# Two attention layers and two feed-forwards on one core: the second feed-forward product of a group is moved into the next pipeline step

## The chip, the core and the metric

The program runs on one core of a Trainium2 chip. The metric is the device time of one execution in microseconds (us): the median of three runs, and beside it one execution taken by the hardware profiler, whose trace the text reads. Engines: PE is TensorE (PEld its weight loads), DVE is VectorE, ACT is ScalarE, POOL is GpSimd, SP is SyncE, which here only sends DMAs.

## The reference

`x` and `ctx_2048` hold 32 batches of 64 rows of 256 numbers, 2048 rows in all. Four residual blocks follow one another:

```
x = x + L0_xattn(layernorm(x), ctx)   # linear attention: relu features of 64 per head, k' v summed, q' (k' v)
x = x + L0_ffn(layernorm(x))          # rms norm * gamma, 8-bit rows, ternary w1 (256 -> 1024), gelu,
                                      # 8-bit rows again, ternary w2 (1024 -> 256)
x = x + L1_xattn(layernorm(x), ctx)   # softmax attention, 16 heads, q, k, v and probabilities on integer grids
x = x + L1_ffn(layernorm(x))          # four experts, silu(gate) * up, down
```

Only the first three lines matter here: the first layer's attention and feed-forward, and the making of the second layer's queries, keys and values.

## The kernel before, in words

The kernel has three parts. `weights` prepares constants. `front` does the first two blocks and makes the queries (`qT`), keys (`kT`) and values (`v1T`) of the second attention. `attention_and_experts` does the rest. The change lies in `front` alone, and the attention starts only when `front` has ended.

`front` cuts the 2048 rows into 16 tiles of 128 rows and works on groups of two tiles, so there are G = 8 groups. It is a software pipeline of ten steps, 0 to 9. Step l does three stages for three groups: stage l for group l (context turned and multiplied, first layer's keys, values and queries, its linear attention, second layer's keys and values), stage a for group a = l - 1 (output projection, norm, first feed-forward product, gelu, 8-bit hidden rows), stage b for group b = l - 2 (norm of the second layer, its query projection, queries on their grid). A group is "live" when its index is between 0 and 7; steps 2 to 7 have all three stages, step 8 has a and b, step 9 has b alone. Steps 3 to 6 are a hardware loop.

Each engine has its own queue and runs its part of a step in the order in which the function `step` of that engine writes it. Engines wait for one another through semaphores; `due(engine, semaphore, n)` is a wait for the value n. Nothing is reordered across a wait on the same engine.

The names that the change and the text use, with the lines under which the profile shows them:

- PE: `turned_product` (L494) gives k0 (bank PAIR0), v1 (bank PAIR0 + 1) and, with yT, q0 (bank TURN). `turn32` (L486) transposes: oT is the attention output of group a (source `y`), yT the normalised rows of group l (source `y` too), rT those of group b (source `z`), and the context of the next group at the end of a step. `row_product` (L502) is wo (output projection of a) and q1 (query projection of b). `values_and_keys` (L537) is called for the two tiles of group l (vk0, vk1). Then come `key_features` (L544), the query features (L653), `hidden` (L576, first feed-forward product), `key_values` (L555), `attend` (L567). w2 is the second feed-forward product (L684): for each tile eight matmuls of 128x256, from the transposed hidden rows `hqT`.
- ACT: evacuates k0 (L741), oT (L746), yT (L750), rT (L757), q0 (L762); `hidden` is gelu (L728), `attended` copies the attention out of PSUM (L713), `scaled` is the first half of the hidden rows' rounding (L733), `context_out` copies the turned context to `ctxT` (L718).
- DVE: `moments` (L816, L820), `normed` (L824), x1 (L937, residual after the attention), v1's evacuation (L945), x2 (L1075, residual after the feed-forward, which waits for w2), `hidden_integers` (L891, writes `hq`), the division of the attention output (L1063 to L1069, writes `y`).
- POOL: the inverse deviations (L1098, L1108, L1120 and `power`, L1089), two bias additions, and the splitting of keys into three parts (last at L1152).
- SP: DMA transposes (L441) of `zq`, of the queries `qn` into `qT`, of the keys `k3` into `kT`, of `hq` into `hqT`, and the context load (L447).
- At the end of the front, `value_integers` (DVE, L908 and L912) rounds the values, `values_turned` (PE, L589) transposes them, and ACT copies them out (L806).

The PSUM banks are TURN 0, OUT 1, PAIR0 2 and 3, PAIR1 4 and 5, HIDDEN 6 and 7.

In the kernel before, PE ends step l with w2 of group a, and so with the wait for the transposed hidden rows that were made at the end of the same step:

```python
                    for i in range(TPG):
                        due(pe, h_turned[i], 16 * a.n + 16)
                        for c in range(FC):
                            last = pe.matmul(bank(OUT)[:, D * i:D * i + D], hqT[:, i, c, :], keep["w2T"][:, c, :],
                                             start=(c == 0), stop=(c == FC - 1))
                        last.then_inc(w2_mm, 1)
```

Of the kernel before, what the change touches and what calls it, by code (L numbers as in the profile page):

```python
# [39 lines left out]
TPG = 2  # L40
# [241 lines left out]
def front(nc, whole, tensors, bank, bank16, both, keep, v1T, qT, x_rows, ctx_rows, w1, w2, gamma, wq1, bq1, bp):  # L282
# [4 lines left out]
    with ExitStack() as stack:  # L287
# [102 lines left out]
        TURN, OUT, PAIR0, PAIR1, HIDDEN = 0, 1, 2, 4, 6  # L390
# [38 lines left out]
        def _(sp):  # L429
# [13 lines left out]
            for l in range(G + 2):  # L443
# [10 lines left out]
                if 0 <= b:  # L454
                    sp.wait_ge(qn_made, b + 1)
                    for i in range(TPG):
                        turned(qT[:, :, TPG * b + i, :].bitcast(U16), qn[:, i].rearrange("p h q -> p (h q)"),
                               q_turned[i])
                if l < G:
                    sp.wait_ge(k3_made, l + 1)  # L460
                    for i in range(TPG):
                        c = GR * l + P * i
                        turned(keep["kT"][:, :, c:c + P].bitcast(U16), k3[:, i].rearrange("p h q -> p (h q)"),
                               k3_turned[i])
                if 0 <= a < G:
# [15 lines left out]
        def _(pe):  # L481
# [111 lines left out]
            def step(l, a, b):  # L593
# [5 lines left out]
                if a.live:  # L599

                    due(pe, o_made, a.n + 1)
                    if l.live:
                        due(pe, x2_made, TPG * a.n)
                    turn32(bank(OUT if l.live else TURN), y, o_turned)
                if l.live:

                    due(pe, on_evac, 2 * TPG * l.n - 2)
                    turned_product(bank(PAIR0 + 1), keep["wkv"][:, :, D:2 * D], ctxT, v1_mm)
                if a.live:

                    due(pe, o_evac, a.n + 1)
                    due(pe, x2_made, TPG * a.n)
                    row_product(bank(OUT), yT, w0T[:, WO], wo_mm)
                if l.live:

                    due(pe, y_made, TPG * l.n + TPG)
                    turn32(bank(TURN), y, y_turned)
                if b.live:

                    due(pe, r_made, TPG * b.n + TPG)  # L620
                    due(pe, gelu, TPG * b.n + TPG)
                    turn32(bank(HIDDEN), z, r_turned)
                if l.live:
                    due(pe, on_evac, 2 * TPG * l.n)
                    for i in range(TPG):
                        values_and_keys(l, i)
# [5 lines left out]
                if b.live:  # L632

                    due(pe, r_evac, b.n + 1)
                    row_product(bank(HIDDEN + 1), rT, keep["w1q"], q1_mm)
# [42 lines left out]
                if a.live:  # L678

                    due(pe, x1_made, a.n + 1)  # L680
                    for i in range(TPG):
                        due(pe, h_turned[i], 16 * a.n + 16)
                        for c in range(FC):
                            last = pe.matmul(bank(OUT)[:, D * i:D * i + D], hqT[:, i, c, :], keep["w2T"][:, c, :],  # L684
                                             start=(c == 0), stop=(c == FC - 1))
                        last.then_inc(w2_mm, 1)
# [7 lines left out]
        def _(act):  # L694
# [41 lines left out]
            def step(l, a, b):  # L736
# [6 lines left out]
                if a.live:  # L743
                    due(act, q0_mm, a.n + 1)
                    due(act, o_turned, a.n + 1)
                    act.copy(both_chunks(yT), bank(OUT if l.live else TURN)).then_inc(o_evac, 1)  # L746
# [54 lines left out]
                if a.live:  # L801
                    if not l.live:
# [10 lines left out]
        def _(dve):  # L813
# [49 lines left out]
            def queries_out(b):  # L863
                due(dve, q1_mm, b.n + 1)
                dve.tensor_tensor(q1[:, :, :].rearrange("p (i h) e -> p i (h e)", i=TPG),
                                  bank(HIDDEN + 1).rearrange("p (i d) -> p i d", i=TPG),
# [47 lines left out]
            def step(l, a, b):  # L914
                if b.live:
                    due(dve, x2_made, TPG * b.n + TPG)
                    dve.nop(nofuse=True)
                    moments(b.n, NORM_Q, q_stat, q_aggr)
# [13 lines left out]
                if first(a):  # L932
                    weights_made(1)
                if a.live:
# [6 lines left out]
                    moments(a.n, NORM_F, f_stat, f_aggr)  # L941
                if l.live:
                    due(dve, v1_mm, l.n + 1)
                    for c in range(KC):
                        dve.tensor_scalar(v1T[:, c, bass.ds(GR * l.n, GR)], bank(PAIR0 + 1)[:, c * GR:c * GR + GR],  # L945
                                          keep["bv1"][:, c:c + 1], None, ALU.add).then_inc(v1_evac, 1)
# [124 lines left out]
                if a.live:  # L1071
                    due(dve, hs_step, 4 * (TPG * a.n + TPG))
                    due(dve, w2_mm, TPG * a.n + TPG)
                    for i in range(TPG):
                        dve.scalar_tensor_tensor(out=x_tile(a.n, i), in0=bank(OUT)[:, D * i:D * i + D],  # L1075
                                                 scalar=hs[:, SCALE, i:i + 1], in1=x_tile(a.n, i),
                                                 op0=ALU.mult, op1=ALU.add).then_inc(x2_made, 1)
# [8 lines left out]
        def _(pool):  # L1086
# [7 lines left out]
            def step(l, a, b):  # L1094
                if b.live:
                    due(pool, q_aggr, TPG * b.n + TPG)
                    pool.nop(nofuse=True)
                    pool.tensor_scalar(var_q[:, :], variance(NORM_Q), LN_EPS, None, ALU.add).then_inc(q_var, 1)  # L1098
                    due(pool, q_var, b.n + 1)
# [606 lines left out]
```

## Time and profile before

| what | value |
|---|---|
| time, median of three runs (lowest to highest) | 1078.78 us (1077.97 to 1079.05) |
| the profiled execution: its own time | 1079.89 us |
| its span in the trace | 1078.2 us |
| mean granted clock of PE over the span, of full speed | 0.87 |
| busy share of the span: PE, DVE, ACT, POOL | 72%, 83%, 67%, 60% |

The 1.7 us between the span and the time of the profiled execution lie around the program. The busy shares are means over three parts of the kernel with different limits, so the rows below are taken by stretch: the steps of the front lie between about 5 and 370 us, the attention and the experts behind that. A timeline row gives start, duration, engine, line, operation, what is written and read, and the count of merged instructions; behind it, in brackets, the time that the engine was idle before it and what ended the wait. The granted clock (PEclk) is a share of 2.4 GHz: 1.00 is that level and 0.50 is 1.2 GHz.

### The profile page before, as it was taken

How to read it: one execution, taken by the hardware profiler on the slowest of the kernel's cores; microseconds unless marked ns; L12 is line 12 of the kernel's file. 1: busy time of each engine (PE TensorE's matmuls, PEld its weight loads, DVE VectorE, ACT ScalarE, POOL GpSimd, SP SyncE). 2: the span in 40 equal slices, each digit the busy share in tenths (PEclk: the TensorE clock that was granted, in tenths of full speed). 3: DMA queues.
4: the chain of work that ended last, by engine and by line, in shares of the span. 5: the costliest groups of instructions: out<-in, count | busy, mean ns of one | idle time of the engine just before them, and what ended most of it. 6: DMA issues, size and time to landing. Idle time of an engine off the chain costs nothing.

```text
span 1078.2 us, 21294 instructions
## 1 busy us (share of the span) xinstructions
PE 779.1 (72%) x7031; PEld 494.5 (46%) x7125; DVE 894.7 (83%) x1654; ACT 717.4 (67%) x774; POOL 645.5 (60%) x637
## 2 busy tenths in 40 slices
PE   6989878987963366766766666667666766667798
PEld 5868667766752123333333323333233333334697
DVE  5858668667757399999999999999999999998343
ACT  2564235235323199989998989998998898997120
POOL 4313122122210069888988988988988898898200
PEclk9999889889876688789888998988998888887799
DMA  8131232133032477676556656656656665655600
GB/s 271 33 54 29 51 69 43 34 68 61 8 58 45 114 151 123 109 119 123 115 110 117 123 109 119 119 107 117 125 111 116 117 117 107 119 114 109 78 40 40
DMA packets 358214, 102.29 MB, mean 95 GB/s; under 512 B 345606, under 2 KB 356124, under 8 KB 358172
## 3 DMA queue, kind: packets, MB, share of 16 engines
q1 hardware_dynamic: 357968, 101.76, 48.0%
q8 instruction: 21, 0.34, 0.1%
q14 instruction: 21, 0.17, 0.0%
q10 hardware_dynamic: 204, 0.02, 0.0%
HBM read 12.34 MB, written 2.10 MB: 13 GB/s over the span
## 4 chain that ended last, share of the span: by engine, by line
DVE 29%; issue 28%; PE 7%; DVEq 1%; DMA 0%; POOL 0%; SPq 0%; POOLq 0%; ACT 0%
DVE s_score L1599 17%; DVE s_score L1607 11%; PE ps L1287 2%; PE ps L1246 1%; PE ps L1550 1%; PE ps L1297 1%; PE ps L1573 1%; PE ps L1271 0%; DVE qT L1387 0%; DVE qT L1373 0%; DVEq L1597 0%; DMA qT<-x_all 0%; DVE s_stats L1377 0%; POOL s_rstd L1430 0%; DVE s_rz L1614 0%
## 5 line engine op out<-in xcount | busy, mean ns | idle before, releaser
L1646 ACT ACTIVATE s_prob<-s_score,s_bias,sq_tile 128x2048 uint8<-128x2048 f32 x256 | 535.9, 2094 | 61.8 <-POOL s_bias L1664 57.5
L1673 POOL TENSOR_SCALAR s_pT<-v1T 128x2048 bf16<-128x2048 uint8 x256 | 486.1, 1899 | 22.2 <-PE ps L1573 0.9
L1550 PE MATMUL ps<-kT,v1T 128*128 128x512 bf16 x938 | 340.3, 444 | 217.4 <-DVE s_score L1607 191.1
L1607 DVE TENSOR_SCALAR_CACHE_REDUCE s_score<-ps,s_smax 128x1024 f32<-128x1024 f32 x256 | 327.9, 1281 | 0.7 <-PE ps L1550 0.7
L1599 DVE TENSOR_SCALAR_CACHE_REDUCE s_score<-ps 128x1024 f32<-128x1024 f32 x256 | 312.4, 1221 | 10.7 <-PE ps L1550 10.6
L1550 PEld LDWEIGHTS ps<-kT,v1T 128*128 128x128 bf16 x1024 | 62.9, 99 | 361.2 <-DVE s_score L1607 343.1
L1573 PEld LDWEIGHTS ps<-w,s_pT 128*128 128x128 bf16 x4096 | 148.8, 100 | 85.7 <-issue 38.7
L1573 PE MATMUL ps<-w,s_pT 128*128 128x16 bf16 x4096 | 145.4, 171 | 3.7 <-POOL s_pT L1673 3.7
L1664 POOL TENSOR_SCALAR s_bias<-s_smax,sq_tile 128x1 f32<-128x1 f32 x256 | 67.8, 265 | 56.8 <-DVE s_score L1607 34.9
L1098 POOL TENSOR_SCALAR f_var_q<-f_mv 128x2 f32<-128x2 f32 x8 | 1.8, 223 | 136.5 <-DVE f_mv L820 136.5
L684 PE MATMUL ps<-w,f_hqT 128*128 128x256 bf16 x128 | 28.3, 413 | 45.6 <-DMA f_hqT<-f_hq 45.6
L1144 POOL TENSOR_SCALAR f_k<-f_k 128x512 bf16<-128x512 f32 x8 | 4.9, 618 | 77.7 <-DVE f_k L1003 77.7
L1646 ACT ACTIVATION_READ_ACCUMULATOR s_prob<-s_score,s_bias,sq_tile 128x1 f32 x256 | 47.7, 187 | 0.0
L741 ACT ACTIVATE f_k0T<-ps,cols 128x256 f32<-128x256 f32 x16 | 6.7, 471 | 57.7 <-PE ps L494 57.7
L684 PEld LDWEIGHTS ps<-w,f_hqT 128*128 128x128 bf16 x128 | 17.7, 143 | 55.1 <-issue 47.9
L1075 DVE SCALAR_TENSOR_TENSOR x_all<-ps,f_hs,x_all 128x256 f32<-128x256 f32 (+1 forms) x16 | 7.0, 479 | 42.9 <-PE ps L684 42.9
L494 PE MATMUL ps<-f_ctxT,early 128*128 128x256 f32 x128 | 36.9, 442 | 1.0 <-ACT f_ctxT L718 1.0
L762 ACT ACTIVATE f_q0T<-ps,cols 128x256 f32<-128x256 f32 x16 | 6.7, 472 | 42.9 <-PE ps L494 42.9
L1373 DVE TENSOR_TENSOR qT<-ps,qT 128x1024 f32<-128x1024 f32 (+1 forms) x4 | 4.9, 1225 | 34.6 <-PE ps L1246 25.3
L1287 PE MATMUL ps<-qT,gu 128*128 128x128 f32 x256 | 32.1, 288 | 0.8 <-ACT qT L1345 0.8
L1287 PEld LDWEIGHTS ps<-qT,gu 128*128 128x128 f32 x256 | 32.0, 205 | 1.4 <-issue 1.1
L1427 POOL TENSOR_SCALAR s_veps<-s_mv 128x4 f32<-128x4 f32 x4 | 0.9, 231 | 50.9 <-DVE s_mv L1381 48.4
(162 smaller groups left out, 1109.7 us busy)
## 6 DMA issues: line engine op xcount, KB each, us to landing
v1T<-qT SPq DMA_DIRECT2D x32, 128.0 KB, 2.9
v1T<-s_prob SPq DMA_TRANSPOSE x256, 3.1
ctx<-in_ctx SPq DMA_DIRECT2D x8, 256.0 KB, 3.0
qT<-in_L_ffn_w SPq DMA_DIRECT2D x2, 1024.0 KB, 6.8
gu<-in_L_ffn_gate_up_proj SPq DMA_DIRECT2D x4, 512.0 KB, 6.0
qT<-x_all SPq DMA_DIRECT2D x16, 128.0 KB, 5.6
out<-qT SPq DMA_DIRECT2D x4, 512.0 KB, 2.8
x_all<-in_x SPq DMA_DIRECT2D x1, 1792.0 KB, 12.1
```

The lines of the kernel that those rows point to most:

```text
L494: last = pe.matmul(dst[:, oc * GR:oc * GR + GR], w[:, c, oc * P:oc * P + P], src[:, c, :], start=(c == 0), stop=(c == KC - 1))
L684: last = pe.matmul(bank(OUT)[:, D * i:D * i + D], hqT[:, i, c, :], keep["w2T"][:, c, :], start=(c == 0), stop=(c == FC - 1))
L1246: last = pe.matmul(self.both(self.OUT)[:, D * i:D * i + D], self.oT[:, c, :].rearrange("p (r e) -> p e r", e=E)[:, i, :], self.keep["wp"][ ...
L1287: last = pe.matmul(self.both((self.GATE, self.UP)[part])[:, cols], self.keep["gu"][:, c, e, n:n + P], self.yT[:, c, e * P:e * P + P], star ...
L1297: last = pe.matmul(self.both(self.GATE)[:, D * i:D * i + D], self.inter[:, i, ic, :], self.keep["dn"][:, i, ic, :], start=(ic == 0), stop= ...
L1550: last = pe.matmul(bank((SA[at.k % 2], SB)[half] + n), q_tile[:, at.slot(), at.head() // 2, at.head() % 2, :], keep["kT"][:, at.head() // ...
L1573: last = pe.matmul(bank(O_BANK + v.slot())[:, cols], pT[:, v.k % NV, n, :], keep["v_int"][:, n, cols], start=(n == 0), stop=(n == KB - 1))
L1599: dve.tensor_scalar(score[:, n, 0:HALF], both(SA[at.k % 2]), 1.0, None, ALU.mult, ALU.max, accum_out=smax[:, n, 0:1]).then_inc(max_a, 1)
L1607: dve.tensor_scalar(score[:, n, HALF:ROWS], both(SB), 1.0, smax[:, n, 0:1], ALU.mult, ALU.max, accum_out=smax[:, n, 1:2]).then_inc(max_b, 1)
L1646: act.activation(prob[:, at.k % NP, :], score[:, n, :], ACT.Exp, bias=bias[:, n:n + 1], scale=sq_tile[:, at.slot(), 0, at.head():at.head() ...
L1664: pool.tensor_scalar(bias[:, at.k % NS:at.k % NS + 1], smax[:, at.k % NS, 1:2], sq_tile[:, at.slot(), 1, at.head():at.head() + 1], LN_UNSI ...
L1673: pool.tensor_scalar(pT[:, v.k % NV, :, :].rearrange("p (w j) q -> p w j q", j=2), words[:, v.k % NW, :].bitcast(U8).rearrange("p (w q j) ...
```

## The change

w2 of a group leaves the end of stage a and becomes the head of stage b, one step later. In PE's order of a step it stands behind k0, v1 and oT and ahead of wo. It writes bank SECOND (7) and no longer OUT. v1 moves ahead of oT. vk1 moves behind rT, and q1 of group b writes bank SECOND too and waits for x2. On DVE x2 and the moments of stage b move from the head of the step to behind v1's evacuation; the normalisation of stage b moves behind x1 and the moments of stage a. The second `hidden_integers` moves behind the division of the attention output. On ACT `attended(l, 1)` changes places with `scaled(a, 1)`. On POOL the inverse deviation of group l goes ahead of that of group b. On SP the keys' transposes go ahead of the queries'. At the end of the front, the values are turned ahead of the last w2, and ACT copies them in step 9. Nothing is computed that was not computed before, and no instruction is added or removed.

```diff
-        TURN, OUT, PAIR0, PAIR1, HIDDEN = 0, 1, 2, 4, 6
+        TURN, OUT, PAIR0, PAIR1, HIDDEN, SECOND = 0, 1, 2, 4, 6, 7
 # SP
-                if 0 <= b:
-                    sp.wait_ge(qn_made, b + 1)
-                    for i in range(TPG):
-                        turned(qT[:, :, TPG * b + i, :].bitcast(U16), qn[:, i].rearrange("p h q -> p (h q)"),
-                               q_turned[i])
                 if l < G:
                     sp.wait_ge(k3_made, l + 1)
...
+                if 0 <= b:
+                    sp.wait_ge(qn_made, b + 1)
...
 # PE
                     turned_product(bank(PAIR0), w0T[:, WK], ctxT, k0_mm)
-                if a.live:
-
-                    due(pe, o_made, a.n + 1)
-                    if l.live:
-                        due(pe, x2_made, TPG * a.n)
-                    turn32(bank(OUT if l.live else TURN), y, o_turned)
-                if l.live:
-
                     due(pe, on_evac, 2 * TPG * l.n - 2)
                     turned_product(bank(PAIR0 + 1), keep["wkv"][:, :, D:2 * D], ctxT, v1_mm)
                 if a.live:
 
+                    due(pe, o_made, a.n + 1)
+                    due(pe, x1_made, a.n)
+                    turn32(bank(OUT), y, o_turned)
+                if b.live:
+
+                    due(pe, gelu, TPG * b.n + TPG)
+                    for i in range(TPG):
+                        due(pe, h_turned[i], 16 * b.n + 16)
+                        for c in range(FC):
+                            last = pe.matmul(bank(SECOND)[:, D * i:D * i + D], hqT[:, i, c, :], keep["w2T"][:, c, :],
+                                             start=(c == 0), stop=(c == FC - 1))
+                        last.then_inc(w2_mm, 1)
+                if a.live:
+
                     due(pe, o_evac, a.n + 1)
-                    due(pe, x2_made, TPG * a.n)
                     row_product(bank(OUT), yT, w0T[:, WO], wo_mm)
                 if l.live:
 
                     due(pe, y_made, TPG * l.n + TPG)
                     turn32(bank(TURN), y, y_turned)
+                    due(pe, on_evac, 2 * TPG * l.n)
+                    values_and_keys(l, 0)
                 if b.live:
 
                     due(pe, r_made, TPG * b.n + TPG)
-                    due(pe, gelu, TPG * b.n + TPG)
                     turn32(bank(HIDDEN), z, r_turned)
                 if l.live:
-                    due(pe, on_evac, 2 * TPG * l.n)
-                    for i in range(TPG):
-                        values_and_keys(l, i)
+                    values_and_keys(l, 1)
...
                     due(pe, r_evac, b.n + 1)
-                    row_product(bank(HIDDEN + 1), rT, keep["w1q"], q1_mm)
+                    due(pe, x2_made, TPG * b.n + TPG)
+                    row_product(bank(SECOND), rT, keep["w1q"], q1_mm)
...
                 if a.live:
-
-                    due(pe, x1_made, a.n + 1)
-                    for i in range(TPG):
-                        due(pe, h_turned[i], 16 * a.n + 16)
-                        for c in range(FC):
-                            last = pe.matmul(bank(OUT)[:, D * i:D * i + D], hqT[:, i, c, :], keep["w2T"][:, c, :],
-                                             start=(c == 0), stop=(c == FC - 1))
-                        last.then_inc(w2_mm, 1)
                     if not l.live:
                         values_turned()
 # ACT
                     attended(l, 0)
                 if a.live:
                     scaled(a, 0)
+                if l.live:
+                    attended(l, 1)
                 if a.live:
                     scaled(a, 1)
-                if l.live:
-                    attended(l, 1)
...
-                if a.live:
-                    if not l.live:
+                if b.live:
+                    if not a.live:
                         act.wait_ge(w2_mm, TPG * G)
 # DVE
-                if b.live:
-                    due(dve, x2_made, TPG * b.n + TPG)
-                    dve.nop(nofuse=True)
-                    moments(b.n, NORM_Q, q_stat, q_aggr)
...
                 if l.live:
                     moments(l.n, NORM_A, stat, aggr)
-                if b.live:
-                    due(dve, q_rstd, b.n + 1)
-                    normed(z, b.n, NORM_Q, rstd_q, r_made)
-                if l.live:
                     due(dve, rstd_made, l.n + 1)
                     due(dve, o_turned, l.n)
                     normed(y, l.n, NORM_A, rstd_a, y_made)
...
+                if l.live:
+                    due(dve, v1_mm, l.n + 1)
...
+                if b.live:
+                    due(dve, w2_mm, TPG * b.n + TPG)
+                    for i in range(TPG):
+                        dve.scalar_tensor_tensor(out=x_tile(b.n, i), in0=bank(SECOND)[:, D * i:D * i + D],
+                                                 scalar=hs[:, SCALE, i:i + 1], in1=x_tile(b.n, i),
+                                                 op0=ALU.mult, op1=ALU.add).then_inc(x2_made, 1)
+                    due(dve, x2_made, TPG * b.n + TPG)
+                    dve.nop(nofuse=True)
+                    moments(b.n, NORM_Q, q_stat, q_aggr)
                 if a.live:
                     due(dve, wo_mm, a.n + 1)
...
                     moments(a.n, NORM_F, f_stat, f_aggr)
+                if b.live:
+                    due(dve, q_rstd, b.n + 1)
+                    normed(z, b.n, NORM_Q, rstd_q, r_made)
...
                     hidden_integers(a, 0)
-                    hidden_integers(a, 1)
-                    if not l.live:
-                        value_integers()
...
                 if a.live:
+                    hidden_integers(a, 1)
                     due(dve, hs_step, 4 * (TPG * a.n + TPG))
-                    due(dve, w2_mm, TPG * a.n + TPG)
...
+                    if not l.live:
+                        value_integers()
```

## Rows read from the trace of the kernel before

**Rows 1.** Windows: busy us (and instructions) of each engine, granted clock, DMA.

```profile
core 0: us, PE busy (x) PEld busy (x) DVE busy (x) ACT busy (x) POOL busy (x), PEclk, DMA share, GB/s
69.73:303.25 233.52, 201.54 (x1099) 165.26 (x1102) 168.97 (x379) 95.31 (x169) 55.54 (x72) 0.91 0.24 46
303.25:370.52 67.27, 25.51 (x108) 17.27 (x110) 33.04 (x68) 13.02 (x16) 7.11 (x10) 0.62 0.29 55
```

**Rows 2.** Waits, 80 to 320 us: total us, times, longest.

```profile
PE ps L684 <- DMA f_hqT<-f_hq: 34.8, 6, 7.0
```

**Rows 3.** Timeline of PE: step 4 and the ends of steps 1 and 7.

```profile
66.05 3.68 PE L567 MATMUL ps<-f_kv,f_qpT 128*128 128x68 f32 x32
...
152.82 3.37 PE L684 MATMUL ps<-w,f_hqT 128*128 128x256 bf16 x16 [6.16 <-DMA f_hqT<-f_hq]
156.02 1.89 PE L494 MATMUL ps<-f_ctxT,early 128*128 128x256 f32 x8
...
162.08 0.60 PE L486 MATMUL ps<-ident,f_z 128*128 128x128 f32 x4
162.52 3.62 PE L537 MATMUL ps<-early,f_ctxT 128*128 128x256 f32 x16
165.97 1.89 PE L502 MATMUL ps<-w1q,f_rT 128*128 128x256 f32 x8
...
181.56 3.68 PE L567 MATMUL ps<-f_kv,f_qpT 128*128 128x68 f32 x32
185.08 0.60 PE L486 MATMUL ps<-ident,ctx 128*128 128x128 f32 x4
191.04 3.57 PE L684 MATMUL ps<-w,f_hqT 128*128 128x256 bf16 x16 [5.36 <-DMA f_hqT<-f_hq]
...
299.57 3.68 PE L567 MATMUL ps<-f_kv,f_qpT 128*128 128x68 f32 x32
```

**Rows 4.** Timeline of ACT at the end of the same step.

```profile
186.57 0.78 ACT L713 COPY f_on<-ps 64x272 f32<-64x272 f32 x2
187.38 0.59 ACT L718 COPY f_ctxT<-ps 128x512 f32<-128x512 f32 x1
```

**Rows 5.** Timeline of DVE in the first half of that step.

```profile
156.30 0.88 DVE L1075 SCALAR_TENSOR_TENSOR x_all<-ps,f_hs,x_all 128x256 f32 x2 [6.64 <-PE ps L684]
...
159.70 0.73 DVE L824 TENSOR_SCALAR f_z<-x_all,f_mv,f_rstd_q 128x256 f32 x2 [0.19 <-POOL f_rstd_q L1089]
...
161.96 0.69 DVE L937 TENSOR_TENSOR x_all<-ps,x_all 128x512 f32 x1 [0.51 <-PE ps L502]
...
163.62 0.25 DVE L820 BATCH_NORM_AGGREGATE f_mv<-f_stats 128x2 f32<-128x6 f32 x2
```

**Rows 6.** Timeline: the key parts on POOL and the transposes that SP sends.

```profile
179.52 1.69 POOL L1152 TENSOR_TENSOR f_k<-f_k 128x512 bf16<-128x512 f32 x1
...
182.06 2.62 SPq L441 DMA_TRANSPOSE qT<-f_qn  x2
...
187.54 2.66 SPq L441 DMA_TRANSPOSE f_hqT<-f_hq  x2
```

**Rows 7.** Windows of PE where its clock changed: busy us, clock, DMA.

```profile
73.50:74.00 0.50, 0.00 (x0) 0.92 1.11 211
265.00:265.50 0.50, 0.00 (x0) 0.57 1.15 212
275.00:275.50 0.50, 0.50 (x3) 0.69 0.00 0
```

**Rows 8.** Timeline behind the last step with all three stages.

```profile
304.49 0.68 DVE L891 TENSOR_SCALAR f_hq<-f_h 128x1024 bf16<-128x1024 f32 x1
...
315.46 3.78 PE L502 MATMUL ps<-early,f_yT 128*128 128x256 f32 x8 [0.73 <-ACT f_yT L746]
...
341.54 3.57 PE L684 MATMUL ps<-w,f_hqT 128*128 128x256 bf16 x16 [6.91 <-DMA f_hqT<-f_hq]
341.63 2.36 DVE L912 TENSOR_SCALAR f_kp<-v1T 128x2048 bf16<-128x2048 f32 x2
344.90 2.95 PE L589 MATMUL ps<-identb,f_kp 128*128 128x128 bf16 x32
```

More of the change, by code:

```diff
@@ L464, in _ @@
                                k3_turned[i])
+                if 0 <= b:
+                    sp.wait_ge(qn_made, b + 1)
+                    for i in range(TPG):
+                        turned(qT[:, :, TPG * b + i, :].bitcast(U16), qn[:, i].rearrange("p h q -> p (h q)"),
+                               q_turned[i])
                 if 0 <= a < G:
@@ L745, in step @@
                     due(act, o_turned, a.n + 1)
-                    act.copy(both_chunks(yT), bank(OUT if l.live else TURN)).then_inc(o_evac, 1)
+                    act.copy(both_chunks(yT), bank(OUT)).then_inc(o_evac, 1)
                 if l.live:
@@ L865, in queries_out @@
                 dve.tensor_tensor(q1[:, :, :].rearrange("p (i h) e -> p i (h e)", i=TPG),
-                                  bank(HIDDEN + 1).rearrange("p (i d) -> p i d", i=TPG),
+                                  bank(SECOND).rearrange("p (i d) -> p i d", i=TPG),
                                   bc(rows[:, BQ1:BQ1 + 1, :], [P, TPG, D]), ALU.add).then_inc(q1_evac, 1)
@@ L933, in step @@
                     weights_made(1)
+                if l.live:
+                    due(dve, v1_mm, l.n + 1)
+                    for c in range(KC):
+                        dve.tensor_scalar(v1T[:, c, bass.ds(GR * l.n, GR)], bank(PAIR0 + 1)[:, c * GR:c * GR + GR],
+                                          keep["bv1"][:, c:c + 1], None, ALU.add).then_inc(v1_evac, 1)
+                if b.live:
+                    due(dve, w2_mm, TPG * b.n + TPG)
+                    for i in range(TPG):
+                        dve.scalar_tensor_tensor(out=x_tile(b.n, i), in0=bank(SECOND)[:, D * i:D * i + D],
[4 more added lines that the diff above has]
+                    moments(b.n, NORM_Q, q_stat, q_aggr)
                 if a.live:
@@ L941, in step @@
                     moments(a.n, NORM_F, f_stat, f_aggr)
+                if b.live:
+                    due(dve, q_rstd, b.n + 1)
+                    normed(z, b.n, NORM_Q, rstd_q, r_made)
                 if l.live:
[L943 to L946, printed above, removed]
                     due(dve, v2_made, 2 * TPG * l.n)
@@ L1071, in step @@
                 if a.live:
+                    hidden_integers(a, 1)
                     due(dve, hs_step, 4 * (TPG * a.n + TPG))
-                    due(dve, w2_mm, TPG * a.n + TPG)
[L1074 to L1077, printed above, removed]
+                    if not l.live:
+                        value_integers()
             dve.memset(own_mask[:, :, :], 0.0).then_inc(mask_cleared, 1)
@@ L1094, in step @@
             def step(l, a, b):
[L1095 to L1099, printed above, removed]
-                    due(pool, r_made, TPG * b.n)
-                    power(rstd_q[:, :], var_q[:, :], q_rstd)
-                    if not a.live:
-                        pool.wait_ge(vq_made, KC)
-                        pool.memset(v1T[:, 0, :], 0.0).then_inc(made, 1)
                 if l.live:
@@ L1115, in step @@
                         pool.wait_ge(made, MADE + PADDED)
+                if b.live:
+                    due(pool, q_aggr, TPG * b.n + TPG)
+                    pool.nop(nofuse=True)
+                    pool.tensor_scalar(var_q[:, :], variance(NORM_Q), LN_EPS, None, ALU.add).then_inc(q_var, 1)
+                    due(pool, q_var, b.n + 1)
+                    due(pool, r_made, TPG * b.n)
+                    power(rstd_q[:, :], var_q[:, :], q_rstd)
+                    if not a.live:
+                        pool.wait_ge(vq_made, KC)
+                        pool.memset(v1T[:, 0, :], 0.0).then_inc(made, 1)
                 if a.live:
```

## The prediction

> **What bounds the kernel now.** First the busy time by stretch. The change touches only the front, so I read it apart from the attention: 233.52 us from the end of step 1's attention product to the end of step 7's, in which PE is busy 201.54, DVE 168.97, ACT 95.31 [rows 1]; then 67.27 us in which the last groups drain through an empty pipeline. In the first stretch PE is the engine to follow, and the reader should see that it is not full: some 32 us are missing, and its clock is 0.91 in the mean. Next the list of waits says who is missing: PE's w2 waited for the transposed hidden rows six times, 34.8 us together [rows 2]. No other wait of PE comes near it. Then PE's timeline of one step [rows 3]: from w2 at 152.82 to the turned context at 185.08 one product follows the other without a gap; the context's transposes end at 185.68, and PE stands for 5.36 us until w2 at 191.04. So PE's order of work plus one DMA round trip sets the step. The period from the attention product of step 1 (66.05) to that of step 7 (299.57) is 233.52/6 = 38.92 us per step.
>
> Last the granted clock. In these six waits the clock fell to 1.2 GHz, and w2 and sometimes k0 behind it ran at that level. The falls came 1.3 to 4.4 us after PE's last matmul (the first at 73.92, the last at 265.07, where the mean of the half microsecond shows where in it the clock changed [rows 7]); three of the six came within 2.4 us. PE then worked 3.0 to 5.95 us at 1.2 GHz before the clock returned (the last time from 269.42 to 275.30), 4.6 us in the mean, which costs half: 2.3 us a step.
>
> **What the change removes.** The wait for hqT. With w2 behind k0, v1 and oT of the next step, PE's next work after the turned context is k0, and k0 needs the evacuated context, which ACT ends at 187.97 [rows 4]. Four pieces of ACT ahead of it change places, but their sum stays, so that end stays. PE's gap shrinks from 5.36 to 187.97 + 0.05 - 185.68 = 2.34 us.
>
> Is hqT there in time? SP's queue is the thing to check, since each transpose takes it about 1.33 us and lands 3.5 us after its issue (187.54 to 191.04, [rows 3, 6]). The keys are ready at 179.52 + 1.69 = 181.21 and now go first, so the queue is free for hqT after four transposes (5.48 us, [rows 6]), near 186.7; the first half of hqT lands near 190.2. The second half of hq moves behind the division of the attention output: `attended(1)` ends one `scaled` piece (1.1 us) earlier, at 186.25 instead of 187.35 [rows 4], the three division steps take 1.3, so hq is done near 188.4 and lands near 191.95. Counted from k0 at 188.02, PE asks for the first half at +3.9 (191.92) and for the second near 192.8. Both are hidden, with 1.7 and 0.8 us to spare. If that cover were gone, each microsecond of lateness beyond it would go on the step.
>
> **The new step, added up.** All at 2.4 GHz, from starts of the timeline [rows 3]. Eight f32 matmuls of 128x256 take half of 165.97 - 162.52 = 3.45, so 1.73; four f32 transposes 162.52 - 162.08 = 0.44. No row shows w2 at this clock; at 1.2 GHz it takes 156.02 - 152.82 = 3.2 or a little more, so between 1.6 and 3.5, and I take 1.72, about half of the longer times.
>
> - k0, v1, oT, w2, wo, yT, vk0: 1.73 + 1.73 + 0.44 + 1.72 + 1.73 + 0.44 + 1.73 = 9.52.
> - A new wait for rT. x2 starts 0.28 after PE's product behind w2 (156.02 and 156.30, [rows 3, 5]), so at +5.90; x2 and its moments take 2.1 to 2.2 (x1 and its moments take 163.87 - 161.96 = 1.91, and x2's operation is 0.19 longer), to +8.09. x1, whose wo ends near +7.6, follows on DVE with its 1.91 to +10.0, because the normalisation for rT now stands behind it; that takes 0.73 [rows 5], to +10.75. PE was free at +9.52 and waits 1.28 us. The inverse deviation on POOL is done meanwhile. Behind this wait on PE stand vk1, q1, q0 and all the rest of the step.
> - rT and vk1: 0.44 + 1.73, so q1 starts at +12.97.
> - q1 to the attention product stays 181.56 - 165.97 = 15.59 [rows 3]. DVE's feed-forward normalisation starts a little sooner before q1 than now, so no new wait there. The new order on POOL and the new banks cost nothing: each of POOL's three deviations comes before DVE asks for it, since DVE has v1's evacuation or x1 to do meanwhile, and bank 7 is free once gelu has read it; without that cover a deviation's two steps on POOL would go on the path.
> - Attention product to the next k0: 188.02 - 181.56 = 6.46.
>
> Sum 35.02 us, against 38.92: 3.90 less, and for six steps 23.4 us, if the clock never falls.
>
> **The clock.** A gap of 2.34 us is left in each of six steps. Bounds from rows: nothing, if the clock holds as it held for 4 us in some gaps, and 6 x 3.0 = 18 us, if it falls each time and stays down as long as the longest case. Three of six falls came within 2.4 us, so I take three falls of 2.3 us: 6.9 us. The Trainium skill ("TensorE: Matmul & The Clock Gate", Part 1) says that the throttled state is the default and activity releases it; by that rule every gap would be followed by work at 1.2 GHz, and the sum is that of rival 2 below. The trace agrees only in part, as the clock outlasted gaps as long as the new one.
>
> **Step 1 and the drain.** In step 1 no w2 stands between oT and wo, so wo waits for oT's evacuation, 0.73 us (as wo did at 315.46, [rows 8]): 0.7 lost. In step 8 oT no longer waits for w2 of group 6. Its hq is ready at 305.17 and lands near 308.7, the second half near 310.7, so w2 at 1.2 GHz ends at 312.4 and wo starts there instead of at 315.46, 3.1 sooner [rows 8]; rT now stands behind x1 and gives back an estimated 0.7. So group 7's chain runs 2.4 sooner, and the rounded values are ready at 343.99 - 2.4 = 341.6. But PE now turns the values before the last w2: 2.95 us, to 344.5, and w2 follows with 1.7 to 3.5 us, ending at 346.3 to 348.0 instead of 345.1. I take +2.1 us for the drain (1.2 to 2.9). ACT's four copies of the values fall behind rT's evacuation, where ACT has nothing else to do and the q1 product and DVE's query steps cover them.
>
> **Sum.** -23.4 + 6.9 + 0.7 + 2.1 = -13.7 us, so 1079.89 becomes 1066.2, and the median of the runs shown, which lies 1.1 us below the profiled execution, becomes 1065.1.
>
> **Rivals.**
> 1. The clock holds in the short gaps. For it: gaps kept the full clock for about 4 us three times; against it: falls after 1.3 and 2.3 us. -23.4 + 2.8 = -20.6: 1058.2.
> 2. The clock falls in every gap. For it: it did so in all six, though they were longer. -23.4 + 13.8 + 2.8 = -6.8: 1072.0.
> 3. Slower. The second, new gap, the 1.28 us wait for rT, makes the clock fall once more in each step. For it: one fall came 1.3 us after the last matmul [rows 7]. Against it: that gap stood behind the attention's short products, while this one has dense f32 products on both sides. Two falls a step at 2.3 us are 27.6: -23.4 + 27.6 + 2.8 = +7.0: 1085.8. It decides when the clock costs more than 20.6/6 = 3.4 us a step, that is 6.9 us of work at 1.2 GHz per step.
> 4. The wait only moves: hqT or the evacuated context comes 2.3 us or more later than I reckon, since the DMA engines are full from 183 to 192 us of that step already, and w2 waits at its new place. With 13.7 us / 6 of lateness beyond the cover nothing is left: about 1079.
>
> **How the numbers follow.** Chances: the forecast 0.50 (1061 to 1069), the clock holds 0.14, the clock falls each time 0.20, slower 0.09, the wait only moves 0.07. The predicted time is 1065.1. The range of 1057 to 1074 takes in the clock that holds and most of the case in which it falls each time; left out are the last two cases and the longest falls. Faster by over 0.2% (about what a measurement of this kernel can tell from no change): 0.50 + 0.14 + 0.20 and a fifth of the last case, 0.86. Within 0.2%: 0.05. Slower: 0.09.
>
> **What would show it.** In the profile of the changed kernel w2's line has no wait for the DMA in steps 3 to 7 (right), or has one (rival 4). PE's largest wait per step is for the context on ACT, near 2.3 us in front of k0, then one near 1.3 us for rT's source on DVE. Attention products follow each other in 35 to 37.5 us. The windows show 1.00 in about half of the gaps; 0.50 behind rT's wait would be rival 3. In the drain the values' transposes come before the last w2, and the attention's first product starts about 11 to 15 us sooner than at 370.5. Wrong would be above all a wait that I don't see because a gap covers it now: DVE was idle 6.6 us in front of x2 [rows 5], and that reserve is used up by the shorter step.

## The result and the profile after

The changed kernel takes 1068.77 us in the median of four runs (1067.03 to 1069.12), the kernel before 1078.38: a ratio of 0.9907, 95% interval 0.989 to 0.9924. That is 9.6 us less, where 13.7 were forecast. In a later comparison (experiment 11) the same program took 1064.52 us, 0.9869 (0.9853 to 0.9886). The two intervals don't meet, so a few us between medians of different comparisons prove nothing by themselves, and the experiments below are read from the steps of their traces. The profiled execution took 1069.09 us, its span is 1067.3.

First the windows by stretch, from the attention product of step 1 to that of step 7 and from there to the first product of the attention (PE, PEld, DVE, ACT, POOL busy, granted clock, DMA):

```profile
67.32:287.58 220.26, 199.59 (x1106) 163.88 (x1104) 165.74 (x376) 97.75 (x169) 55.76 (x72) 0.95 0.27 51
287.58:358.30 70.72, 30.38 (x141) 20.94 (x140) 35.67 (x75) 14.94 (x20) 7.08 (x10) 0.60 0.30 54
```

Six steps take 220.26 us instead of 233.52 [rows 1, 3], that is 36.71 a step instead of 38.92, at a mean clock of 0.95 instead of 0.91. So the steps give 13.3 us, more than the 10.9 by which the span fell; other stretches take something back. Next what PE waited for, between 80 and 300 us (total, times, longest):

```profile
PE ps L494 <- ACT f_ctxT L715: 12.7, 5, 2.6
PE ps L486 <- DVE f_z L821: 5.5, 6, 1.1
PE ps L486 <- DVE f_y L1068: 3.2, 1, 3.2
PE ps L612 <- DMA f_hqT<-f_hq: 1.3, 1, 1.3
```

w2 (now L612) waits for the DMA once, in step 8, where it waited six times for 34.8 us [rows 2]. In its place stand the two waits of the forecast: k0 for the context, 2.5 us a step, and rT for DVE, about 1. (The wait for `f_y` belongs to step 8.) Then PE's timeline; the first row is k0 and v1 of step 2, then comes step 4 up to k0 and v1 of step 5 (start, duration, what):

```profile
73.91 6.75 PE L494 MATMUL ps<-f_ctxT,early 128*128 128x256 f32 x16 [2.47 <-ACT f_ctxT L715]
...
149.97 3.72 PE L494 MATMUL ps<-f_ctxT,early 128*128 128x256 f32 x16 [2.54 <-ACT f_ctxT L715]
...
153.96 1.91 PE L612 MATMUL ps<-w,f_hqT 128*128 128x256 bf16 x16
...
160.71 0.66 PE L486 MATMUL ps<-ident,f_z 128*128 128x128 f32 x4 [0.94 <-DVE f_z L821]
...
178.52 3.68 PE L567 MATMUL ps<-f_kv,f_qpT 128*128 128x68 f32 x32
...
185.19 5.40 PE L494 MATMUL ps<-f_ctxT,early 128*128 128x256 f32 x16 [2.55 <-ACT f_ctxT L715]
```

The reader should see two things. A step whose clock holds lasts 185.19 - 149.97 = 35.22 us, 0.2 more than added up. And the same sixteen matmuls, k0 and v1, take 3.72 us in step 4 and 5.40 or 6.75 in others. In steps 2 to 7 they take 6.75, 6.52, 3.72, 5.40, 5.40 and 3.72; beyond six times 3.72 that is 9.2 us. The windows name the cause (busy us of PE, granted clock):

```profile
146.82:150.00 3.18, 0.64 (x7) 1.00 1.08 215
185.50:186.00 0.50, 0.50 (x4) 0.89 1.15 206
223.00:223.50 0.50, 0.50 (x4) 0.94 0.55 103
```

In the gap ahead of 149.97 the clock held. In steps 2 and 3, whose pairs take longest, it fell within the gap, near 73.25 and 110.8 us. In steps 5 and 6 it fell after k0 had begun: in the half microsecond from 185.50 PE was busy throughout, and the clock still went from 2.4 to 1.2 GHz.

Last the drain, which holds the values' part of the change (DVE's rounding of the values, PE's transposes of them, the last w2):

```profile
299.81 2.95 PE L502 MATMUL ps<-early,f_yT 128*128 128x256 f32 x8
...
325.19 2.36 DVE L909 TENSOR_SCALAR f_kp<-v1T 128x2048 bf16<-128x2048 f32 x2
327.61 3.60 PE L589 MATMUL ps<-identb,f_kp 128*128 128x128 bf16 x32 [9.42 <-DVE f_kp L909]
331.00 2.73 PE L612 MATMUL ps<-w,f_hqT 128*128 128x256 bf16 x16
```

### The profile page after: what moved, and what is told of

Read it like the earlier page. It is cut to its first block, busy times and chain, and to the rows that moved or that the text cites. A ratio compares the mean times of both kernels' runs of the same rounds, so it can differ in the third digit from the quotient of the medians.

```text
span 1067.3 us, 21371 instructions
## 1 busy us (share of the span) xinstructions
PE 799.2 (75%) x7125; PEld 494.5 (46%) x7125; DVE 893.1 (84%) x1654; ACT 719.5 (67%) x774; POOL 645.8 (61%) x637
## 4 chain that ended last, share of the span: by engine, by line
DVE 29%; issue 29%; PE 6%; DVEq 1%; DMA 0%; POOL 0%; SPq 0%; POOLq 0%; ACT 0%
DVE s_score L1596 17%; DVE s_score L1604 10%; PE ps L1284 2%; PE ps L1243 1%; PE ps L1547 1%; PE ps L1294 1%; PE ps L1268 0%; DVE qT L1384 0%; PE ps L1570 0%; DVE qT L1370 0%; DVEq L1594 0%; DMA qT<-x_all 0%; DVE s_stats L1374 0%; POOL s_rstd L1427 0%; DVE s_rz L1611 0%
## 5 line engine op out<-in xcount | busy, mean ns | idle before, releaser
L1547 PE MATMUL ps<-kT,v1T 128*128 128x512 bf16 x1024 | 373.1, 454 | 197.6 <-DVE s_score L1604 179.2
L1661 POOL TENSOR_SCALAR s_bias<-s_smax,sq_tile 128x1 f32<-128x1 f32 x256 | 67.9, 265 | 57.8 <-DVE s_score L1604 36.2
L494 PE MATMUL ps<-f_ctxT,early 128*128 128x256 f32 x128 | 41.2, 492 | 16.2 <-ACT f_ctxT L715 16.2
L494 PEld LDWEIGHTS ps<-f_ctxT,early 128*128 128x128 f32 x128 | 31.7, 253 | 24.5 <-issue 11.1
L821 DVE TENSOR_SCALAR f_y<-x_all,f_mv,f_rstd_a 128x256 f32<-128x256 f32 (+1 forms) x16 | 9.1, 610 | 32.1 <-PE ps L486 30.9
L754 ACT COPY f_rT<-ps 128x512 f32<-128x512 f32 x8 | 4.7, 587 | 45.2 <-PE ps L486 45.2
L555 PEld LDWEIGHTS ps<-f_v,f_kp 128*128 128x128 f32 x256 | 29.8, 192 | 1.1
```

The source lines that it names most:

```text
L494: last = pe.matmul(dst[:, oc * GR:oc * GR + GR], w[:, c, oc * P:oc * P + P], src[:, c, :], start=(c == 0), stop=(c == KC - 1))
L555: last = pe.matmul(bank((PAIR0, PAIR1)[i] + j // 4)[:, n * (j % 4):n * (j % 4) + n], kp[:, i, j * P:j * P + P], v2[:, i, j].rearrange("p b ...
L1547: last = pe.matmul(bank((SA[at.k % 2], SB)[half] + n), q_tile[:, at.slot(), at.head() // 2, at.head() % 2, :], keep["kT"][:, at.head() // ...
L1661: pool.tensor_scalar(bias[:, at.k % NS:at.k % NS + 1], smax[:, at.k % NS, 1:2], sq_tile[:, at.slot(), 1, at.head():at.head() + 1], LN_UNSI ...
```

## The experiments

All times are medians of four runs; "changed kernel" is the one above. The idle matmuls of some of them are additional work whose result nobody reads.

**1. Idle matmuls in the gap.** Is the rest of the loss the clock?

```diff
                 if follows(l):
                     context_turned(l.n + 1)
+                if a.live and follows(l):
+                    due(pe, x1_made, a.n + 1)
+                    for n in range(10):
+                        pe.matmul(bank(OUT), identb[:, :], keep["w1T"][:, 0, 0:512], start=True, stop=True)
```

> The changed kernel with ten idle bf16 matmuls of 128x512 (their result is never read) behind the turned context of steps 1 to 6, so that PE works while it waits for the context. Theory, that the lost part of the gain is the clock: k0 and v1, which take 6.75, 6.52, 3.72, 5.40, 5.40 and 3.72 us in the changed kernel, take 3.7 in all six steps, the clock stays at 1.00 from step 1 to 7, and the time falls by 9.2 us from 1068.8 to about 1059.6. Rival, that the ten matmuls (2.2 us at 2.4 GHz in a gap of 2.5) only move the start of k0, or that the slow k0 has another cause: 1068 to 1071.

Measured: 1057.93 us, ratio 0.981 (0.9793 to 0.9827). PE's timeline of this kernel in steps 2 and 3, and its window over the six steps:

```profile
73.82 3.72 PE L494 MATMUL ps<-f_ctxT,early 128*128 128x256 f32 x16 [0.31 <-ACT f_ctxT L719]
...
108.79 3.72 PE L494 MATMUL ps<-f_ctxT,early 128*128 128x256 f32 x16 [0.39 <-ACT f_ctxT L719]
```

```profile
67.23:278.28 211.05, 203.32 (x1165) 163.14 (x1164) 165.78 (x376) 97.64 (x169) 55.75 (x72) 1.00 0.29 53
```

All six pairs take 3.72, the clock is 1.00, and the six steps are 9.21 us shorter than in the changed kernel. The theory stands to a tenth; the rest of the 10.8 us lies in the drain and behind it.

**2. rT behind both products of values and keys.**

```diff
                     values_and_keys(l, 0)
+                    values_and_keys(l, 1)
                 if b.live:
                     due(pe, r_made, TPG * b.n + TPG)
                     turn32(bank(HIDDEN), z, r_turned)
                 if l.live:
-                    values_and_keys(l, 1)
...
+                if l.live:
+                    due(pe, y_evac, l.n + 1)
+                    turned_product(bank(TURN), w0T[:, WQ], yT, q0_mm)
                 if b.live:
                     due(pe, r_evac, b.n + 1)
                     due(pe, x2_made, TPG * b.n + TPG)
                     row_product(bank(SECOND), rT, keep["w1q"], q1_mm)
-                if l.live:
-                    due(pe, y_evac, l.n + 1)
-                    turned_product(bank(TURN), w0T[:, WQ], yT, q0_mm)
```

> The changed kernel with both products of values and keys ahead of the transposes rT, and q0 between rT and q1. Theory, that PE's wait for rT (0.7 to 1.06 us in each of six steps) is on the path: it goes, the step falls by about 1 us, and the time by 5.5 to 6 us to about 1063. Rival, that DVE's chain behind rT (the feed-forward normalisation waits for rT) sets the step: the first feed-forward product waits for zqT instead, and the time stays at 1068 to 1069.

Measured: 1052.91 us, 0.9749 (0.9723 to 0.9775), far more than expected, in runs that spread from 1049.61 to 1056.13. Two rows of k0 and v1 with the clock held:

```profile
143.79 3.72 PE L494 MATMUL ps<-f_ctxT,early 128*128 128x256 f32 x16 [2.55 <-ACT f_ctxT L715]
...
177.85 3.71 PE L494 MATMUL ps<-f_ctxT,early 128*128 128x256 f32 x16 [2.55 <-ACT f_ctxT L715]
```

The step is 34.06 us instead of 35.22, so the wait was on the path and is worth 1.16 x 6 = 7.0 us. In the profiled execution the clock fell in three steps instead of four and cost 5.8 instead of 9.2; that and a drain 2.2 shorter make up the rest there (10.3 + 2.2 + 0.5 of 12.9 us of span). Of the 15.9 us of the median only the 7.0 are shown to be the order's; that the spread of the four runs comes from the falls is likely, but the other three runs left no trace.

**3. The values behind the last w2 again.**

```diff
                         last.then_inc(w2_mm, 1)
+                    if not a.live:
+                        values_turned()
...
-                if a.live:
-                    if not l.live:
-                        values_turned()
```

> The changed kernel with the values turned behind the last w2, as in the kernel before, and not ahead of it. Theory, that this part of the change holds the last w2 back (it starts at 331.0 us, though its hidden rows were sent at 321.7 and should have landed near 325.2): w2 ends near 328.7 instead of 333.7, and the time falls by about 5 us to 1063.8. Rival, that the chain behind it waits for the values in any case: 1068 to 1069.

Measured: 1059.68 us, 0.9826 (0.9809 to 0.9842). The last w2 of this kernel, with the values' rounding still running:

```profile
318.83 2.61 SPq L441 DMA_TRANSPOSE f_hqT<-f_hq  x2
...
322.19 3.57 PE L612 MATMUL ps<-w,f_hqT 128*128 128x256 bf16 x16 [6.89 <-DMA f_hqT<-f_hq]
322.30 2.36 DVE L908 TENSOR_SCALAR f_kp<-v1T 128x2048 bf16<-128x2048 f32 x2
```

w2 starts 3.4 us after its rows were sent and ahead of the rounded values. From the attention product of step 7 to the first product of the attention it is 349.58 - 284.82 = 64.8 us instead of 70.7, 6.0 less. Not all of that is the order: with the values first the same stretch lasts 68.5 to 70.7 us in five profiled executions (the changed kernel and experiments 1, 2, 6 and 11), with the values last 64.8 to 66.7 in four (3, 5, 7 and 10). Most of that spread lies ahead of group 7's second `hidden` product. From the start of that product to the attention it is 41.5 to 42.0 us against 36.2 to 37.0, so this part of the change costs 4.5 to 5.9 us. The other 3 us of the median lie in the steps (217.8 instead of 220.3: four falls again, but of 1.7 us each) and behind the front.

**4. w2 at the head of the step.** Everything of the change but the cover.

```diff
+                if b.live:
+                    due(pe, gelu, TPG * b.n + TPG)
+                    for i in range(TPG):
+                        due(pe, h_turned[i], 16 * b.n + 16)
...
+                        last.then_inc(w2_mm, 1)
                 if l.live:
                     due(pe, ctx_evac, l.n + 1)
...
-                if b.live:
-                    due(pe, gelu, TPG * b.n + TPG)
-                    for i in range(TPG):
-                        due(pe, h_turned[i], 16 * b.n + 16)
...
-                        last.then_inc(w2_mm, 1)
```

> The changed kernel with w2 at the head of the step, ahead of k0, so that only the cover of the transposes is taken away again. Theory, that the gain is the hidden DMA: PE waits for hqT until about 2.7 us after the moment at which k0 starts now, w2 runs at 1.2 GHz for 3.4 us, the wait for rT goes, and a step takes some 2 us more than now: 1079 to 1083, the kernel before again or worse. Rival, that the gain comes from the new order on DVE, ACT and SP: 1069 to 1072.

Measured: 1092.07 us, 1.0123 (1.0106 to 1.0139), slower than the kernel before. PE's waits between 80 and 300 us:

```profile
PE ps L600 <- DMA f_hqT<-f_hq: 23.2, 5, 5.2
PE ps L486 <- DVE f_z L821: 8.9, 6, 1.7
PE ps L502 <- ACT f_yT L743: 4.4, 6, 0.7
```

Six steps take 312.06 - 67.13 = 244.9 us, 40.8 each. Without the cover, the products that run while the transposes are under way, the rest of the change gains nothing: the new order is then 1.9 us a step worse than the old one. My size was off, since I let the wait for rT vanish; it grew to 1.5 us, and wo lost the product that stood between it and oT's evacuation, 0.73 us.

**5. The first three together.** The edits are those of 1, 2 and 3.

> The changed kernel with the first three experiments together: ten idle matmuls in the gap, the order of rT and q0, the values behind the last w2. Theory, that the three losses lie one behind the other on the path: six steps of 34.06 us (the step without a fall of the clock in the second experiment) instead of 220.3 us together are 204.4, and the drain is 64.8 instead of 70.7: 21.8 us less than 1068.8, about 1047. Rival, that they overlap and DVE becomes the bound of the step: 1050 to 1056.

Measured: 1045.09 us, 0.9692 (0.9676 to 0.9708). The six steps take 271.26 - 67.09 = 204.2 us, 34.03 each. In the steps the losses add up: 16.1 us less than in the changed kernel, where 9.2 and 7.0 stood for them, and DVE is not in the way. The drain lasts 66.7 us, 4.0 less and not 6.0.

**6. The next context turned and copied earlier.**

On PE (first part) and on ACT (second part):

```diff
+                if follows(l):
+                    context_turned(l.n + 1)
                 if l.live:
                     attend(l, 0)
                 if l.live:
                     attend(l, 1)
-                if follows(l):
-                    context_turned(l.n + 1)
...
+                if follows(l):
+                    context_out(l.n + 1)
                 if l.live:
                     due(act, o_made, l.n)
                     attended(l, 0)
...
-                if follows(l):
-                    context_out(l.n + 1)
```

> The changed kernel with the next context turned ahead of the attention products and copied out by ACT ahead of them, so that k0 follows the attention product without a gap. Theory, that the gap of 2.5 us is ACT's tail in front of k0 and the hidden DMA is the next bound: k0 starts 2.5 us sooner, w2 then waits about 1.3 us for hqT, so a step is 34.0 to 34.5 us, with fewer falls of the clock: 1055 to 1062. Rival, that ACT's order is tight and the copy delays the attention's evacuation: 1068 or more.

Measured: 1051.97 us, 0.9764 (0.9747 to 0.978), below the expected range. One step's w2, which now comes in two halves:

```profile
109.04 1.05 PE L612 MATMUL ps<-w,f_hqT 128*128 128x256 bf16 x8 [0.30 <-DMA f_hqT<-f_hq]
111.37 1.05 PE L612 MATMUL ps<-w,f_hqT 128*128 128x256 bf16 x8 [1.29 <-DMA f_hqT<-f_hq]
```

The wait for the context is gone, w2 waits 1.2 to 1.6 us for its rows, and the six steps take 271.21 - 67.40 = 203.8 us, 33.97 each. No fall of the clock came in steps 2 to 7 (granted clock 1.00 from 67.40 to 271.21 us). The size I had missed was that: all 9.2 us of the clock go with the gap.

**7. The same, w2 one product later.** Edits 2, 3 and 6, vk0 ahead of w2, and on DVE `values_and_keys(l, 1)` directly behind `values_and_keys(l, 0)`.

> The early context of the run before it, the order of rT and q0 and the values behind the last w2, and w2 one more product later (behind vk0), with DVE taking both tiles' values and keys one behind the other. Theory, that PE alone then sets the step: some 31.7 us of products at 2.4 GHz, 32 to 33 us a step with small waits, and the drain of 64.8: 1035 to 1042. Rival, that DVE (27.3 us of work in a step) becomes the bound: 34 us a step and 1046 to 1050.

Measured: 1034.72 us, 0.9597 (0.9581 to 0.9613), just below the expected range; 32.45 us a step, as expected, with one wait left:

```profile
67.58:262.27 194.69, 189.11 (x1102) 156.20 (x1101) 163.81 (x376) 96.74 (x168) 55.83 (x72) 1.00 0.31 57
```

```profile
PE ps L486 <- DVE f_z L821: 5.5, 6, 1.1
```

**8. The queries' transposes ahead of the keys' again.** On the kernel of experiment 1, so that the clock does not blur it.

```diff
+                if 0 <= b:
+                    sp.wait_ge(qn_made, b + 1)
...
                 if l < G:
                     sp.wait_ge(k3_made, l + 1)
...
-                if 0 <= b:
-                    sp.wait_ge(qn_made, b + 1)
...
```

> The changed kernel with the ten idle matmuls, so that no fall of the clock blurs the comparison, and with the queries' transposes ahead of the keys' on SP, as in the kernel before. Theory, that the new order on SP is worth nothing because w2 asks for hqT late enough (0.8 us of cover for the second half): 1057 to 1059 as with the matmuls alone, no wait in front of w2. Rival, that SP's order makes the cover: w2 waits 0.5 us or more in each step, 1060 to 1063.

Measured: 1060.25 us, 0.9831 (0.9814 to 0.9847). The steps are the same (278.26 - 67.22 = 211.04 us, 211.05 in experiment 1), and w2 waits in none of them. In step 8 it waits 2.75 us instead of 0.86:

```profile
285.50 2.67 SPq L441 DMA_TRANSPOSE f_hqT<-f_hq  x2
...
288.98 3.57 PE L612 MATMUL ps<-w,f_hqT 128*128 128x256 bf16 x16 [2.75 <-DMA f_hqT<-f_hq]
```

The median lies in the rival's range, but the rival's mechanism, a wait in each step, is absent. So the theory holds for the steps, and SP's new order is worth some 2 us where nothing covers the transposes, in the drain, which I had not thought of.

**9. Idle matmuls in the kernel before.** 22 of them ahead of the wait for hqT, in steps 1 to 6.

```diff
                     due(pe, x1_made, a.n + 1)
+                    if follows(l):
+                        for n in range(22):
+                            pe.matmul(bank(OUT), identb[:, :], keep["w1T"][:, 0, 0:512], start=True, stop=True)
                     for i in range(TPG):
                         due(pe, h_turned[i], 16 * a.n + 16)
```

> The kernel before with 22 idle bf16 matmuls of 128x512 (their result is never read) in PE's gap in front of w2, in steps 1 to 6; the wait for hqT stays. Theory, that part of what the change removes was the price of the clock and not the wait itself: w2 takes 1.7 to 1.9 us instead of 3.2 to 3.4, k0 1.9 each time, 2.3 us less in each of six steps, 1064 to 1066. Rival, that the wait alone set the kernel before: 1076 to 1079.

Measured: 1066.63 us, 0.9888 (0.9872 to 0.9905). One step's w2 there, and the window over the six steps:

```profile
112.27 1.05 PE L687 MATMUL ps<-w,f_hqT 128*128 128x256 bf16 x8 [0.49 <-DMA f_hqT<-f_hq]
113.47 1.05 PE L687 MATMUL ps<-w,f_hqT 128*128 128x256 bf16 x8 [0.15 <-DMA f_hqT<-f_hq]
```

```profile
66.91:288.10 221.19, 217.07 (x1226) 170.06 (x1236) 167.23 (x376) 95.82 (x169) 55.66 (x72) 1.00 0.26 50
```

Keeping PE at 2.4 GHz brings the kernel before as far as the change brought it: 36.87 us a step instead of 38.92 [rows 3]. With experiment 1 this parts the gain of the steps in two. At a clock of 1.00 on both sides, six steps take 221.19 us in the old order and 211.05 in the new, so the covered wait is worth 10.1 us. The price of the clock falls from 12.3 us (233.52 - 221.19) to 9.2, which gives the other 3.1 of the 13.3. In step 1 w2 stands directly behind the idle matmuls, without a wait, so they may hold it back there by up to 0.7 us.

**10. The seventh, with rT's wait covered too.** q0 ahead of rT, and q1 behind the first tile's key features.

```diff
+                if l.live:
+                    due(pe, y_evac, l.n + 1)
+                    turned_product(bank(TURN), w0T[:, WQ], yT, q0_mm)
                 if b.live:
                     due(pe, r_made, TPG * b.n + TPG)
                     turn32(bank(HIDDEN), z, r_turned)
...
                     key_features(l, 0)
+                if b.live:
+                    due(pe, r_evac, b.n + 1)
+                    due(pe, x2_made, TPG * b.n + TPG)
+                    row_product(bank(SECOND), rT, keep["w1q"], q1_mm)
+                if l.live:
                     due(pe, v0_evac, TPG * l.n + TPG)
```

> The seventh experiment with q0 ahead of rT and q1 behind the first tile's key features, so that both PE's wait for rT (0.94 us) and the wait for rT's evacuation are covered by products. Theory, that PE still sets the step there: 32.45 us a step become 31.5 and the time falls by 5 to 6 us to about 1029. Rival, that DVE's chain behind rT takes over as the bound: 1033 to 1036.

Measured: 1030.63 us, 0.9555 (0.9534 to 0.9575), the fastest of all:

```profile
66.56:254.96 188.40, 187.57 (x1096) 156.49 (x1101) 161.62 (x372) 96.05 (x168) 55.39 (x72) 1.00 0.32 59
```

PE is busy 187.57 of 188.40 us, 31.4 a step. The steps are now bound by PE's products at full clock; only 0.8 us of 188.4 is left as waits. They are 6.3 us shorter than in experiment 7, as expected; the medians differ by 4.1, where 5 to 6 were expected, and experiment 7's profiled execution was the slowest of its four.

**11. The changed kernel once more.**

> The changed kernel once more. Theory, that the falls of the clock in the gap differ from execution to execution: the pairs k0 and v1 of the six steps take other values than 6.75, 6.52, 3.72, 5.40, 5.40 and 3.72 us, while the step without a fall stays at 35.2 us; 1066 to 1070. Rival, that the falls are fixed by the program: the same six values.

Measured: 1064.52 us, 0.9869 (0.9853 to 0.9886), a little below the expected range. k0 and v1 take 6.48, 3.71, 5.40, 3.72, 5.40 and 5.41 us: the falls differ from execution to execution, as they differ between the steps of one. The span is 4.4 us shorter than in the first profile of this program, but only 1.4 of that lies in the steps. The drain gives 1.7 (69.02 instead of 70.72) and the stretch behind the front 1.1 (707.9 instead of 709.0).

## Why the prediction was right, and where it was not

- **What bounds the kernel: shown.** w2's wait for its transposed rows set the step, and without its cover nothing is gained (experiment 4). Of the 13.3 us that six steps gained, about 10.1 are the covered wait and 3.1 the cheaper clock (experiments 1 and 9). The forecast's terms were 23.4 - 13.8 = 9.6 for the first and 13.8 - 6.9 = 6.9 for the second: the wait came as forecast, the clock did not.
- **hqT in time: shown.** No wait of w2 in steps 2 to 7. The cover is thin as reckoned: with k0 2.5 us sooner (experiment 6), w2 waits 1.2 to 1.6.
- **The new step.** 35.22 us measured, 35.02 added up. Nearly all of the difference is the gap in front of k0, 2.47 to 2.55 us (2.34 forecast); the wait for rT is 0.7 to 1.06 (1.28 forecast). Experiment 1 has six such steps: 211.05 us, 22.5 less than before, where 23.4 were forecast.
- **The clock: the term that was mis-sized.** I took three falls of 2.3 us, 6.9. It was four falls and 9.2 us in the profiled execution and four and 7.8 us in that of experiment 11; one fall cost 1.7 to 3.0 us, 2.3 in the mean of the first profile, so the price of a fall was right and their number was not. I counted falls only within the length of the gap, but in steps 5 and 6 the fall came after PE had resumed, in the middle of k0. Neither rival 1 nor rival 2 came about: two of six gaps kept the clock. The steps with the falls in the gap took 37.9 and 38.1 us, above the 37.5 that I had named as the upper end. The Trainium skill's rule ("TensorE: Matmul & The Clock Gate", Part 1), that the throttled state is the default and activity releases it, fits experiments 1 and 9, where work without use keeps the clock at 1.00. That work after every gap would run at 1.2 GHz was my inference from it, and the gap ahead of k0 at 149.97 contradicts it.
- **Rival 3, a second fall at the wait for rT:** none came, in any of the profiled executions of the changed kernel. **Rival 4:** excluded by the missing wait of w2.
- **Step 1: +0.7 forecast,** 1.0 measured (67.32 against 66.05, of which 0.27 was there a step earlier).
- **The drain: the step that failed.** I had group 7's chain 2.4 us sooner and +2.1 us in all; it was -0.2 (70.72 against 70.95). The values were rounded 40.0 us behind the attention product of step 7 instead of 44.4, so 4.4 sooner. wo began 3.7 us sooner instead of 3.1 (12.23 us behind that product instead of 15.89) and ran partly at 2.4 GHz (2.95 us instead of 3.78, [rows 8]), and the 0.7 that rT was to give back was not lost. SP's new order, which I had costed at nothing, is worth some 2 us of this (experiment 8). The cost of turning the values ahead of the last w2 was real: 4.5 to 5.9 us (experiment 3), where the forecast holds 2.1 + 2.4 = 4.5. In experiment 11 the same drain was 69.0, which is -1.9.
- **Behind the front: not forecast.** From the first product of the attention to the end it is 709.0 us instead of 707.7. In other runs it is 707.6 to 708.6, with the same program there; the mean clock in that stretch is 0.84 in this execution and 0.85 to 0.87 in the others. That the one follows from the other was not tried.

Together, in the profiled executions: -22.5 + 9.2 + 1.0 - 0.2 + 1.3 and 0.3 ahead of step 1 make -10.9 us of span. The clock came out 2.3 us dearer than forecast and the drain 2.3 us cheaper; that the two cancel is luck. So is part of the nearness of 1068.77, and of 1064.52, to 1065.1: the same program moves by 4 us between comparisons.

## What to carry to other kernels

A wait that is moved away leaves two things to look for: the next wait in the same queue, and the clock that the remaining gap costs; idle matmuls in the gap tell in one run how much of the loss is which. Then fill the gap with real work: here the turned context could be made 3.5 us sooner with nothing but a change of order, and with two more products put in front of waits the step came down to PE's own work. A part of a change that touches only the drain (the values ahead of the last product) deserves its own run, since there nothing covers it.

## What was not expected of the hardware

The clock fell while PE worked: in the changed kernel at 185.5 to 186.0 and 223.0 to 223.5 us, up to 1.3 us after k0 had begun. Such a late fall cost 1.7 us, a fall within the gap 2.8 and 3.0, beyond the gap of 2.5 us itself. In the profiled executions of experiments 6, 7 and 10, where that gap is gone and no single wait of PE in steps 2 to 7 lasts longer than 1.3 us, 2.4 GHz were kept through all six steps.
